# Group norm and first convolution in one stage

**Trace summary.** How to read it: one execution, slowest core, us unless ns; L and a number is a source line. 1 busy time by engine, 2 the same in 40 slices (tenths; PEclk the granted TensorE clock), 3 DMA queues, 4 the chain that set the end, 5 groups by cost and what they waited for, 6 DMA issues and landing times. The chain is left out here.

```text
span 28326.5 us, 285110 instructions
## 1 busy us (share of the span) xinstructions
PE 18128.9 (64%) x62778; PEld 5308.2 (19%) x62778; DVE 25923.5 (92%) x24083; ACT 16975.7 (60%) x23653; POOL 25540.9 (90%) x11268
## 2 busy tenths in 40 slices
PE   6666666666666666666666666666666666663383
PEld 1111111111111111111111111111111111110141
DVE  8999999999999999999999999999999999996211
ACT  5666666666666666666666666666666666663132
POOL 8999999999999999999999999999999999994000
PEclk8888888878888888888888888888888888886696
DMA  5555555555555555555555555555555555557757
GB/s 187 198 199 200 199 200 199 198 198 200 198 198 198 198 198 199 198 199 198 201 200 198 198 199 199 198 199 198 198 199 198 199 198 200 199 199 185 152 119 177
DMA packets 1896823, 5506.87 MB, mean 194 GB/s; under 512 B 346354, under 2 KB 610306, under 8 KB 1882258
## 3 DMA queue, kind: packets, MB, share of 16 engines
q1 hardware_dynamic: 1894792, 5485.39, 57.7%
HBM read 4678.99 MB, written 805.60 MB: 194 GB/s over the span
## 5 line engine op out<-in xcount | busy, mean ns | idle before, releaser
L781 POOL TENSOR_TENSOR drive<-du_rep,b_rep 128x1024 f32<-128x1024 f32 x8192 | 19145.8, 2368 | 307.5 <-DVE state L714 176.8
L714 DVE TENSOR_TENSOR_SCAN decay<-decay,drive 128x512 f32<-128x512 f32 x10752 | 12622.8, 1212 | 128.7 <-POOL drive L781 53.1
L584 ACT ACTIVATE decay<-delta_rep,a_neg 128x1016 f32<-128x1016 f32 x8192 | 8993.6, 1106 | 591.0 <-DMA delta_rep<-delta_spread 451.0
L445 PE MATMUL y_bank<-read,sel_f 128*32 128x512 f32 x32768 | 5368.9, 786 | 2015.0 <-DVE gated L736 1800.5
L727 DVE TENSOR_TENSOR read<-decay,c_rep 128x1024 f32<-128x1024 f32 (+1 forms) x5632 | 6491.6, 1153 | 0.0
L714 DVE TENSOR_TENSOR_SCAN state<-decay,drive 128x512 f32<-128x512 f32 x5120 | 6162.9, 1204 | 0.2 <-ACT decay L584 0.2
L794 POOL TENSOR_TENSOR read<-state,c_rep 128x1024 f32<-128x1024 f32 x2560 | 6053.2, 2365 | 0.1
L580 ACT COPY decay<-zeros 128x8 f32<-128x8 f32 x5632 | 946.5, 168 | 6923.9 <-DVE read L727 6877.8
L422 PE MATMUL p_bank<-e_one,sel_f 128*128 128x512 f32 x2048 | 1601.7, 874 | 2818.9 <-ACT e_one L565 2641.0
L399 PE MATMUL p_bank<-xt,taps 128*128 128x512 f32 x4096 | 2090.2, 632 | 989.8 <-ACT u L530 514.0
L409 PE MATMUL p_bank<-u,to_dt 128*128 128x512 f32 x2048 | 1517.0, 831 | 1868.4 <-ACT vpos L535 1250.9
(11 more groups left out here) (92 smaller groups left out, 14508.4 us busy)
## 6 DMA issues: line engine op xcount, KB each, us to landing
du_rep<-du_spread SPq DMA_DIRECT2D x2048, 512.0 KB, 6.2
delta_rep<-delta_spread SPq DMA_DIRECT2D x2048, 512.0 KB, 5.6
b_rep<-bc_spread SPq DMA_DIRECT2D x2048, 512.0 KB, 7.6
c_rep<-bc_spread SPq DMA_DIRECT2D x2048, 512.0 KB, 4.3
du_spread<-e_log SPq DMA_DIRECT2D x512, 512.0 KB, 2.7
delta_spread<-e_one SPq DMA_DIRECT2D x512, 512.0 KB, 3.6
xt<-in_xs SPq DMA_DIRECT2D x1024, 128.0 KB, 3.5
bc_spread<-bc SPq DMA_DIRECT2D x1024, 64.0 KB, 1.6
```

The lines of the kernel that those rows point to most:

```text
L445: mm = nc.tensor.matmul(y_bank[32 * j:32 * j + 32, :], gather, read[:, (ROW * m + j) % READ_RING, px(d)], start=(m == 0 and d == FWD), sto ...
L584: nc.scalar.activation(inner(place[:, :]), inner(delta_rep[:, j, :]), ACT.Exp, scale=a_neg[s][:, ROW * j + m:ROW * j + m + 1]).then_inc(s_ ...
L714: nc.vector.tensor_tensor_scan(to[:, ::step], decay[PLACE[h][q]][:, px(d)][:, ::step], drive[:, q % DRIVE_RING, px(d)][:, ::step], 0.0, AL ...
L781: nc.gpsimd.tensor_tensor(drive[:, q % DRIVE_RING, :], du_rep[h][:, j, :], b_rep[:, m, :], ALU.mult).then_inc(s_drive, 1)
```

**Timings so far.**

| what | us |
|---|---|
| time, median of 3 (28336.45 to 28341.01) | 28339.8 |
| the profiled execution, its own time | 28328.42 |
| its span | 28326.5 |
| stage of the group norm, first issue 25861.96 to next stage's 26560.00 | 698.0 |
| stage of the weights, 26560.00 to 26697.07 | 137.1 |
| stage of convolution 1, 26697.07 to 27248.84 | 551.8 |
| over the span, busy: VectorE, GpSimd, TensorE, ScalarE | 25923.5, 25540.9, 18128.9, 16975.7 |
| DMA moved | 5506.87 MB, 194 GB/s mean |

**Reference program.**

```python
x_rec = 0.5 * (xr + xc)                       # scans along rows and along columns
xg = x_rec.reshape(b, 4, c // 4, h, w)        # 4 groups of 16 channels, one image at a time
mu, var = mean and variance of xg over (2, 3, 4)
xg = (xg - mu) * lax.rsqrt(var + 1e-5)
x2 = silu(xg.reshape(b, c, h, w) * gn_w + gn_b) + x
y1 = conv3x3(x2, w1)                          # 64 -> 64 channels, float32, padding 1
out = relu(batchnorm(y1))                     # statistics over all 8 images
out2 = batchnorm(conv3x3(out, w2)) + x2
return relu(out2)
```

**Modification.** The stages of group norm and convolution 1 become one, placed after the weights. The padded image tile takes x straight from the input, in 16 transfers, and VectorE adds the normalized rows to it there, so that it is both the image of the convolution and the source of the store of x2; the load of x2 for convolution 1 is gone. Only the two edge rows are sent from one half to the other, on chip. Columns come in quarters of 8 transfers into two buffers. The order of work on SyncE and VectorE is written out: while image b is convolved, columns of image b+1 are added to its rows, after each measured quarter; normalize(b+1) follows the last of them.

```diff
-def norm_stage(nc, xs, rec, x2, gn, consts):
+def norm_conv_stage(nc, xs, rec, x2, y1, w, gn, bn, consts, out_affine):
...
+        PIECES, TILE_COLS = 4, 4
+        WIDTH = TILE_COLS * SEQS
         rows = [sb(f"n_rows{n}", [P, HP]) for n in range(2)]
-        res = [sb(f"n_res{n}", [P, HP]) for n in range(2)]
-        colp = sb("n_cols", [P, HP])
+        colp = [sb(f"n_cols{n}", [P, HP // PIECES]) for n in range(2)]
+        img = [sb(f"n_img{n}", [P, ROWS, W]) for n in range(2)]
+        out = sb("n_out", [P, 2, 4 * HALF])
...
+        acc = [[ctx.enter_context(nc.psum_tensor(f"c1_acc{n}_{h}", [P, HALF], F32)) for h in range(2)]
+               for n in range(4)]
+        mean_ps = acc[3][1]
...
-            def load(b, n):
-                at_least(sp, s_out, 32 * (b - 1))
-                for src, dst in ((rec, rows[n]), (xs, res[n])):
-                    for h in range(2):
-                        sp.dma_start(dst[64 * h:64 * h + 64, :].rearrange("c (t p) -> c t p", p=PX),
-                                     src[bass.ds(b * 16 + 8 * h, 8)].rearrange("t c p -> c t p")
-                                     ).then_inc(s_rowx[n], 16)
-                at_least(sp, s_sum, b)
+            sp.dma_start(bnt[:, :], bn).then_inc(s_w, 16)
+            sp.dma_start(c_avg[:, :], consts[:, P:2 * P]).then_inc(s_w, 16)
+            def load_rows(b, n):
+                at_least(sp, s_x2, b - 1)
                 for h in range(2):
-                    dst = colp[64 * h:64 * h + 64, :].rearrange("c (t r p) -> c t r p", r=SEQS, p=64)
-                    src = rec[bass.ds(TILES + b * 16, 16)].rearrange("t c (r p) -> c t r p", p=SIDE)
-                    for t in range(16):
-                        sp.dma_start(dst[:, t], src[:, t, :, 64 * h:64 * h + 64]).then_inc(s_col, 16)
-            def store(b, n):
-                sp.wait_ge(s_res, b + 1)
-                for h, dst in enumerate(both_halves(x2[bass.ds(b, 1)])):
-                    sp.dma_start(dst, res[n][64 * h:64 * h + 64, :]).then_inc(s_out, 16)
-            load(0, 0)
-            load(1, 1)
+                    sp.dma_start(rows[n][64 * h:64 * h + 64, :].rearrange("c (t p) -> c t p", p=PX),
+                                 rec[b * 16 + 8 * h:b * 16 + 8 * h + 8].rearrange("t c p -> c t p")
+                                 ).then_inc(s_rows[n], 16)
+            def load_cols(b, k):
+                at_least(sp, s_sum, PIECES * b + k - 1)
+                for h in range(2):
+                    to = colp[k % 2][64 * h:64 * h + 64, :].rearrange("c (t r p) -> c t r p", r=SEQS, p=64)
+                    for t in range(TILE_COLS):
+                        tile = TILES + b * 16 + TILE_COLS * k + t
+                        src = rec[tile:tile + 1].rearrange("t c (r p) -> (t c) r p", p=SIDE)
+                        sp.dma_start(to[:, t], src[:, :, 64 * h:64 * h + 64]).then_inc(s_col[k % 2], 16)
+            def load_x(b, n):
+                at_least(sp, s_conv, BLOCKS // 2 * (b - 1))
+                at_least(sp, s_x2out, 32 * (b - 1))
+                at_least(sp, s_halo[n], 32 * (b // 2))
+                for h in range(2):
+                    for k in range(8):
+                        tile = b * 16 + 8 * h + k
+                        sp.dma_start(img[n][64 * h:64 * h + 64, 1 + SEQS * k:1 + SEQS * (k + 1), 1:1 + SIDE],
+                                     xs[tile:tile + 1].rearrange("t c (r w) -> (t c) r w", w=SIDE)
+                                     ).then_inc(s_x[n], 16)
+            def send_over(b, n):
+                sp.wait_ge(s_x2, b + 1)
+                sp.dma_start(img[n][0:64, ROWS - 1, 1:1 + SIDE], img[n][64:128, 1, 1:1 + SIDE]
+                             ).then_inc(s_halo[n], 16)
+                sp.dma_start(img[n][64:128, 0, 1:1 + SIDE], img[n][0:64, ROWS - 2, 1:1 + SIDE]
+                             ).then_inc(s_halo[n], 16)
+            def store_image(b, n):
+                for h, to in enumerate(both_halves(x2[b:b + 1])):
+                    sp.dma_start(to.rearrange("c (r w) -> c r w", w=SIDE),
+                                 img[n][64 * h:64 * h + 64, 1:1 + SIDE // 2, 1:1 + SIDE]
+                                 ).then_inc(s_x2out, 16)
+            def store_quarter(b, q):
+                sp.wait_ge(s_copy, BLOCKS * b + 4 * q + 4)
+                for h, half in enumerate(both_halves(y1[b:b + 1])):
+                    sp.dma_start(half[:, 4 * q * HALF:4 * (q + 1) * HALF],
+                                 out[64 * h:64 * h + 64, q % 2, :]).then_inc(s_out[q % 2], 16)
+            load_rows(0, 0)
+            load_cols(0, 0)
+            load_cols(0, 1)
+            sp.wait_ge(s_zero, 2)
+            load_x(0, 0)
+            load_cols(0, 2)
+            load_cols(0, 3)
+            load_rows(1, 1)
+            load_x(1, 1)
             for b in range(BATCH):
-                store(b, b % 2)
+                n = b % 2
+                more = b + 1 < BATCH
+                send_over(b, n)
+                if more:
+                    load_cols(b + 1, 0)
+                    load_cols(b + 1, 1)
+                store_image(b, n)
                 if b + 2 < BATCH:
-                    load(b + 2, b % 2)
-            sp.wait_ge(s_out, 32 * BATCH)
+                    load_rows(b + 2, n)
+                store_quarter(b, 0)
+                if more:
+                    load_cols(b + 1, 2)
+                store_quarter(b, 1)
+                if more:
+                    load_cols(b + 1, 3)
+                store_quarter(b, 2)
+                store_quarter(b, 3)
+                if b + 2 < BATCH:
+                    load_x(b + 2, n)
+            sp.wait_ge(s_x2out, 32 * BATCH)
+            for n in range(2):
+                sp.wait_ge(s_out[n], 64 * BATCH)
...
+            for n in range(2):
+                nc.vector.memset(img[n][:, :, :], 0.0).then_inc(s_zero, 1)
+            dve.wait_ge(s_w, 64)
+            def add_cols(b, n, k):
+                if k == 0:
+                    dve.wait_ge(s_rows[n], 32 * (b // 2 + 1))
+                dve.wait_ge(s_col[k % 2], 16 * 2 * TILE_COLS * (2 * b + k // 2 + 1))
+                part = rows[n][:, :].rearrange("p (h w) -> p h w", w=SIDE)[:, :, WIDTH * k:WIDTH * (k + 1)]
+                nc.vector.tensor_tensor(part, part, colp[k % 2][:, :].rearrange("p (w h) -> p h w", w=WIDTH),
+                                        ALU.add).then_inc(s_sum, 1)
+            def normalize(b, n):
                 c = CHAIN * b
-                dve.wait_ge(s_rowx[n], 32 * (b - n) + 64)
-                dve.wait_ge(s_col, 16 * 32 * (b + 1))
-                nc.vector.tensor_tensor(rows[n][:, :].rearrange("p (h w) -> p h w", w=SIDE),
-                                        rows[n][:, :].rearrange("p (h w) -> p h w", w=SIDE),
-                                        colp[:, :].rearrange("p (w h) -> p h w", w=SIDE),
-                                        ALU.add).then_inc(s_sum, 1)
-                dve.wait_ge(s_sum, b + 1)
+                dve.wait_ge(s_sum, PIECES * (b + 1))
...
                 dve.wait_ge(s_act, b + 1)
-                nc.vector.tensor_tensor(res[n][:, :], res[n][:, :], rows[n][:, :],
-                                        ALU.add).then_inc(s_res, 1)
-            dve.wait_ge(s_w, 32)
-            over_images(dve, image)
+                dve.wait_ge(s_x[n], 256 * (b // 2 + 1))
+                nc.vector.tensor_tensor(inside(n), inside(n),
+                                        rows[n][:, :].rearrange("p (h w) -> p h w", w=SIDE),
+                                        ALU.add).then_inc(s_x2, 1)
+            def measure(b, q):
+                for m in range(4 * q, 4 * q + 4):
+                    dve.wait_ge(s_copy, BLOCKS * b + m + 1)
+                    nc.vector.bn_stats(c_stats[:, b * BLOCKS + m, :],
+                                       out[:, q % 2, (m % 4) * HALF:(m % 4 + 1) * HALF]).then_inc(s_stat, 1)
+            for k in range(PIECES):
+                add_cols(0, 0, k)
+            for b in range(BATCH):
+                normalize(b, b % 2)
+                for q in range(4):
+                    measure(b, q)
+                    if b + 1 < BATCH:
+                        add_cols(b + 1, (b + 1) % 2, q)
+            dve.wait_ge(s_stat, BATCH * BLOCKS)
...
+            pe.wait_ge(s_w, 64)
+            for b in range(BATCH):
+                n = b % 2
                 pe.wait_ge(s_bn, CHAIN * b + 3)
-                nc.tensor.matmul(mean_ps[:, :], avg[:, :], ms[:, :], start=True,
+                at_least(pe, s_copy, BLOCKS * b)
+                nc.tensor.matmul(mean_ps[:, 0:2], avg[:, :], ms[:, :], start=True,
                                  stop=True).then_inc(s_mean, 1)
-            over_images(pe, image)
+                pe.wait_ge(s_x2, b + 1)
+                pe.wait_ge(s_halo[n], 32 * (b // 2 + 1))
+                for m in range(BLOCKS // 2):
+                    at_least(pe, s_copy, BLOCKS * b + 2 * m - 6)
+                    for t in range(KTAPS):
```

(137 more changed lines are left out.)

**Outcome.** Change in run time: -1.1%.

| what | before | after |
|---|---|---|
| median, us | 28339.68 (28336.45 to 28341.01, 4 runs) | 28036.85 (28034.6 to 28044.53, 4 runs) |
| the profiled execution's span, us | 28326.5 | 28042.7 |
| group norm + convolution 1, us | 698.0 + 551.8 = 1249.8 | 959.1, in one |
| stage of the weights, us | 137.1 | 137.3 |
| convolution 2 and end stage, us | 615.3 + 462.4 | 617.1 + 461.6 |

The kernel became 303 us faster, 0.9894 of the time before (95% interval 0.9877 to 0.9911). The stages are timed as before, by first DMA issues: 26004.83 to 26963.97 is the joined stage. In the two profiled executions it accounts for 290.7 us of a difference of 284; the scans ended 5.6 us later, and the other stages moved by under 2 us each. What is left between 284 and 303 is the scatter of whole executions: the profiled one of before lay 11 us under its median, the one of after 8 us over.

The account below looks back on a forecast made before the run. It took the norm as DMA-bound, convolution 1 as TensorE-bound; joined, 109 + 7 x 114 + 74 = 981 us, 269 less than 1250, with the queue holding columns back. It predicted 28070 us, range 28000 to 28125.

Parts of the forecast that it names:

- The norm bound by transfers, the convolution by TensorE, so that joining them overlaps the two: Group norm, 698 us, bound by DMA; convolution 1, 552 us, by TensorE; the change lets transfers run under matmuls.
- What isn't overlapped is the norm itself, 29.4 us from the last addition of columns to the addition of x: Joined stage: normalize(b+1) comes behind image b's last measured quarter, so TensorE waits; 29.4 us of a 38 us stretch.
- The queue holds the last columns to 78 us into a convolution, period 114 us: Joined stage: x2's store and the next rows precede columns 2 and 3; last columns land about 78 us in, period 114.
- 109 us before the first convolution: Start of the joined stage: the first image needs 109 us until its convolution.
- 74 for the last image: End of the joined stage: the last image takes about 74 us from the start of its convolution.
- If nothing holds the columns back, 100 to 105 us: Joined stage, if the queue doesn't hold columns back: period about 100 to 105 us, kernel time near the range's low end.
- The 100: Joined stage, an image's chain: 38 us of normalizing, last quarter, copies, measuring and edge rows, with the convolution 100 us.
- 3 us for the edge rows: Joined stage, between normalizing and the next convolution: sending the edge rows takes 3 us, the forecaster's estimate.
- The 104 us of transfers an image: Joined stage, DMA per image: 81 us as in the norm, 19 for y1, some 4 for shorter pieces, 104.
- The way to a slower kernel, TensorE's clock staying at half after each pause: Joined stage: convolution 124 us, period 162, kernel near 28465 us; chance of slower by over 0.2% is 0.04.

**Why the prediction was right.**

The main cause of the measured 303 us: transfers of the group norm now run under the matmuls of the convolution. With all work and all transfers kept, but the norm's transfers issued only behind each image's convolution, the kernel took 28419.85 us, 383 more than the changed kernel's 28036.85 and 79 more than the kernel before (28340.96 beside it). The second cause is the load of x2 that is gone, 4.2 MB an image: put back as a load of the same size, it cost 105 us (28142.3 us). It has value only with the overlap: before, it ran under a convolution in which TensorE was busy throughout and the transfer engines 0.59 of the time. Each of the two figures is what taking one thing back costs, so they don't add up to 303.

- *The norm bound by transfers, the convolution by TensorE, so that joining them overlaps the two.* Right. Length times DMA share, the transfer work was 712 of 698 us in the norm and 326 of 552 in the convolution; it is 882 of 959 us in the joined stage. With one tap of nine, so 54 us of matmuls an image less, the kernel became only 47 us faster, most of it in the last image and the period before it.
- *What isn't overlapped is the norm itself, 29.4 us from the last addition of columns to the addition of x.* Right (the rows of before give 29.3, and so do those of after): 33.0 us from the start of a last quarter's addition to the end of the addition of x (26418.03 to 26451.00), with the 3.6 us of that quarter in it.
- *The queue holds the last columns to 78 us into a convolution, period 114 us.* The queue was rightly named, the size a little high, and one wait was left out. The last columns were added from 75.6 us on, and the periods were 111.4 us, the seventh 103.6. But from the second image on VectorE never waited over 0.7 us for columns: it waited for the copies of the convolution's result, and these had waited 24.1 us for the store of the first quarter, which stands behind the same two transfers, the store of x2 and the next rows. The columns stand directly behind such a store, and both waits end within about 1 us of each other; that the wait left out was no longer than the one named is luck. No run holds back only one of them. The period is the term that was off. With 109 us before the first convolution (110.4 by the edge rows' issue) and 74 for the last image (76.8), the sum was 981 us, the stage took 959.1; seven periods of 110.3 in place of 114 took 26 us away, and the first and the last image added 4. The forecast of the kernel, 28070, was 33 us above the measured time; 22 of them are these, and the other 11 no stage shows. Issuing the columns ahead of the next rows, with the store of x2 in two halves between them, brought the period to 105.6 us, which confirms that the order held the image back, by the columns, the stores or both.
- *If nothing holds the columns back, 100 to 105 us.* Just missed, and the lower end was out of reach. The 100 took 61.9 us for the convolution and 3 us for the edge rows, which was an estimate without a row; with the columns first they took 64.7 and 5.2 us in the image looked at, and its chain 105.9 us. The 104 us of transfers an image, 4 of them for shorter pieces without a row, were counted too, and they are close to what was measured as a floor: with the columns first 105.6 us, with 9 us taken out of the normalizing 104.6, with both 105.3, all at 201 to 202 GB/s. The changed kernel runs at 111.4 us with 191 GB/s, 6 us above that floor. With both cuts an image that was ready waited 14.8 us for its edge rows, against 2.5 us in the changed kernel.
- *The way to a slower kernel, TensorE's clock staying at half after each pause.* It didn't happen. In a period's first 8 us of matmuls the granted clock was 0.61, then 1.00 for the rest of the image, and the image took 65 us in place of 61.9. These 3 us hardly matter here, since 54 us of matmuls less an image shortened a period by only 1.3 us.

**What to carry to other kernels.**

When a stage full of transfers stands beside a stage full of matmuls, multiply each one's length by its DMA share: the sum estimates what joining can reach, and the time without transfers what it can win. It isn't an exact floor: with the columns first, or with 9 us less normalizing, this product was 110 us a period, and the period 105.6 and 104.6. Bytes divided by the rate that the mix reaches gave 105. A joined stage needs its transfers issued while the matmuls run; joined in the same program but issued one after the other, it can lose to the two stages, here by 79 us. Count transfers per period as a floor before a shorter chain is tried: two changes, an order of issue and 9 us less of normalizing, each brought 6 to 7 us a period, and together no more. And look at which wait ended last: here the last columns were held in the queue, but the copies, waiting for a store behind the same transfers, were held as long.

**What the runs showed of the hardware.**

Transfers that SyncE issues are served about in the order of issue, and a short one waits with the long ones ahead of it. The two edge-row transfers, 32 KB each, let the convolution start 2.5 us after their issue with the queue nearly drained (transfer engines at 0.43 in the 5.6 us before), and 7.9 us after it behind a load of x. The Trainium skill says of this, in "DMA: Bandwidth & Descriptors", section "Queues, rings and completion order", that on each engine descriptors are consumed in the order of the ring; the trace agrees, with these 7.9 us.

The mix of this stage never went above 202 GB/s as a mean over six periods, whether it held 21.2 or 25.3 MB an image (201 to 202, and 200). In "DMA: Bandwidth & Descriptors", section "Specifications", the Trainium skill gives some 358 GB/s as the limit of HBM for one core. No mean over a stage or over periods here comes near it (the highest is 218 GB/s, in the end stage): by that figure an image's 21.2 MB would take an estimated 59 us, and the measured floor is 105.

TensorE started the convolutions after pauses of some 20 us. In the image looked at the granted clock was 0.61 over the first 8 us, so mostly the lower level (1.2 GHz), and then 1.00 (2.4 GHz) to the end:

```profile
26342.00:26350.00 8.00, 7.58 (x44) 2.65 (x48) 0.00 (x0) 0.00 (x0) 0.00 (x0) 0.61 0.71 144
26350.00:26407.00 57.00, 57.00 (x536) 21.53 (x528) 14.74 (x13) 13.23 (x23) 0.00 (x0) 1.00 0.99 201
26407.00:26451.00 44.00, 0.95 (x6) 0.50 (x2) 31.30 (x35) 15.32 (x14) 0.00 (x0) 0.53 1.04 192
```

These are windows of one image of the kernel after: start of the convolution, its rest, and the normalizing. The cost is 3 us an image against the 61.9 of before.
